# Score masks written into PSUM by ScalarE and VectorE for five groups, in place of a mask matmul

**Profile.** How to read it: one execution, slowest core, us unless ns; L and a number is a source line. 1 busy time by engine, 2 the same in 40 slices (tenths; PEclk the granted TensorE clock), 3 DMA queues, 4 the chain that set the end, 5 groups by cost and what they waited for, 6 DMA issues and landing times.

```text
span 188.2 us, 4236 instructions
## 1 busy us (share of the span) xinstructions
PE 181.1 (96%) x1569; PEld 163.7 (87%) x1569; DVE 115.3 (61%) x278; ACT 111.0 (59%) x382; POOL 83.5 (44%) x79
## 2 busy tenths in 40 slices
PE   7899999999999999998899999999999999999991
PEld 2588887899988888987799999999899999999991
DVE  0745664600266777788847778887457556655653
ACT  3155885166487766668859342675947665865700
POOL 1038859498023333335541034223315758394600
PEclk9999999999999999999999999999999999999997
DMA  5999917756500000029210048899019899321324
GB/s 180 361 408 414 354 26 212 165 138 260 186 5 0 0 3 0 5 51 386 81 73 26 0 158 290 288 388 349 2 22 347 253 340 373 75 28 17 72 78 129
DMA packets 18203, 30.79 MB, mean 164 GB/s; under 512 B 1630, under 2 KB 13621, under 8 KB 18091
## 3 DMA queue, kind: packets, MB, share of 16 engines
q1 hardware_dynamic: 16848, 28.77, 45.3%
q0 software_dynamic: 672, 0.59, 2.4%
q10 hardware_dynamic: 664, 1.18, 1.8%
HBM read 26.31 MB, written 1.80 MB: 149 GB/s over the span
## 4 chain that ended last, share of the span: by engine, by line
PE 79%; ACT 8%; DVE 5%; DMA 4%; issue 1%; DVEq 0%; SPq 0%; ACTq 0%
PE bank L1327 15%; PE bank L1343 12%; PE bank L1061 12%; PE bank L1163 8%; ACT e_sb L536 7%; PE bank L1035 7%; PE bank L1206 4%; DMA patches_sb<-patches 4%; PE bank L1143 3%; PE bank L1126 2%; DVE neg_max L742 2%; PE bank L1018 2%; PE bank L984 2%; PE bank L1114 1%; PE bank L1354 1%; PE bank L990 1%
## 5 line engine op out<-in xcount | busy, mean ns | idle before, releaser
L536 ACT ACTIVATE e_sb<-bank,neg_max 111x111 f32<-111x111 f32 (+1 forms) x96 | 31.7, 354 | 13.3 <-DVE neg_max L742 13.3
L392 POOL TENSOR_TENSOR e_sb<-e_sb,row_inv 111x444 f32<-111x444 f32 (+1 forms) x24 | 20.1, 845 | 35.9 <-DVE row_inv L761 35.9
L1327 PE MATMUL bank<-xe_sb,w 128*128 128x93 f32 x256 | 29.8, 275 | 0.2 <-issue 0.2
L1327 PEld LDWEIGHTS bank<-xe_sb,w 128*128 128x128 f32 x256 | 29.2, 192 | 0.5 <-issue 0.4
L424 POOL TENSOR_TENSOR w_lo<-w,w_hi 128x1024 fp32r<-128x1024 f32 x8 | 21.3, 2666 | 9.3 <-ACT w_hi L599 5.9
L599 ACT ACTIVATE w_hi<-w 128x1024 fp32r<-128x1024 f32 x16 | 16.0, 1050 | 9.7 <-PE bank L1343 9.7
L1061 PE MATMUL bank<-lnT_hi,w_hi 128*128 128x296 f32 x64 | 20.7, 324 | 0.2 <-DVE kT_sb L775 0.2
L536 ACT ACTIVATION_READ_ACCUMULATOR e_sb<-bank,neg_max 111x1 f32 (+1 forms) x96 | 20.8, 217 | 0.0
L640 ACT ACTIVATE bank<-bank,b_sb 128x93 f32<-128x93 f32 x64 | 15.8, 313 | 6.0 <-PE bank L1327 6.0
L1061 PE MATMUL bank<-lnT_hi,wqk_lo 128*128 128x296 f32 x64 | 19.2, 299 | 0.0
L1061 PE MATMUL bank<-lnT_lo,w_hi 128*128 128x296 f32 x64 | 19.0, 298 | 0.0
(11 more groups left out here) (161 smaller groups left out, 455.1 us busy)
## 6 DMA issues: line engine op xcount, KB each, us to landing
w<-w SPq DMA_DIRECT2D x16, 1024.0 KB, 7.4
patches_sb<-patches SPq DMA_DIRECT2D x4, 384.0 KB, 8.0
w_raw<-wv SPq DMA_DIRECT2D x1, 1024.0 KB, 10.8
w_raw<-wq SPq DMA_DIRECT2D x1, 1024.0 KB, 13.5
w_raw<-wk SPq DMA_DIRECT2D x1, 1024.0 KB, 16.2
wo_sb<-wo SPq DMA_DIRECT2D x1, 1024.0 KB, 18.5
wT_sb<-wT ACTq DMA_DIRECT2D x2, 384.0 KB, 5.2
b_sb<-b SPq DMA_DIRECT2D x1, 744.0 KB
```

The source lines that it names most:

```text
L392: pool.tensor_tensor(e, e, row_inv[0:n, g % 2, b, :].unsqueeze(2).to_broadcast([n, 4, n]), ALU.mult).then_inc(norm_ready, 1)
L536: act.activation(e_sb[0:n, g % 2, b, j, 0:n], score_bank(g, b)[0:n, j * W3:j * W3 + n], ACT.Exp, bias=neg_max[0:n, g % 2, b, j:j + 1], acc ...
L1327: last = mm(bank[UP_BANKS[q]][:, k * CAP:(k + 1) * CAP], w1_sb[e][:, c, hc * 128:(hc + 1) * 128], xe_sb[:, c, e, :], start=c == 0, stop=c ...
```

**Starting point.**

- time, median of 3: 189.76 us (189.5 to 189.79)
- profiled execution: its time, its span: 190.04 us, 188.2 us
- TensorE matmuls busy: 181.1 us, 96%
- VectorE busy: 115.3 us, 61%
- ScalarE busy: 111.0 us, 59%
- GpSimd busy: 83.5 us, 44%
- mask matmuls (L1109): 20, first at 52.0 us, last at 91.4 us, 392 ns each by the records

**Task.**

```python
scores = jnp.einsum('bhid,bhjd->bhij', Q, K)
band = (jnp.abs(diff) <= half * DIL) & (diff % DIL == 0)      # all true for 37 tokens
columns = jnp.where(band[None, None], scores, jnp.float32(0.0))
attn = jax.nn.softmax(columns, axis=-1)
out = attn @ V
```

**Change tried.** For groups 3 to 7 the mask matmuls go. Bank 0 of group s+2 gets its mask from ScalarE at the end of step s, bank 1 from VectorE, both by a copy out of SBUF of a constant 111x111, repeated four times; all score matmuls of these groups then add to what lies in the bank. Groups 1, 2 and 8 to 10 keep the matmul.

```diff
+        MASK_WRITTEN = [3, 4, 5, 6, 7]
...
 # ScalarE
+            def write_mask(g):
+                if g in MASK_WRITTEN:
+                    act.wait_ge(exp_ready, 8 * (g - 2) + 4)
+                    act.activation(score_bank(g, 0)[0:W3, 0:4 * W3].rearrange("p (j n) -> p j n", j=4), other_images,
+                                   ACT.Copy).then_inc(mask_ready[0], 1)
             for step in range(NG):
                 exps(step, 0)
                 if 2 <= step < WO_STEP:
                     copy_oT(step - 2)
                 exps(step, 1)
+                write_mask(step + 2)
...
 # VectorE
+            def write_mask(g):
+                if g in MASK_WRITTEN:
+                    dve.wait_ge(exp_ready, 8 * (g - 1))
+                    dve.tensor_copy(score_bank(g, 1)[0:W3, 0:4 * W3].rearrange("p (j n) -> p j n", j=4), other_images)                       .then_inc(mask_ready[1], 1)
...
                     if early_max(step + 1):
                         row_max(step + 1, 0)
                     inverse_sums(step, 1)
+                    write_mask(step + 2)
                     late_qk(late_unit(step, 2))
...
 # TensorE, scores(g)
-                    if g >= 2:
+                    if g in MASK_WRITTEN:
+                        pe.wait_ge(mask_ready[b], MASK_WRITTEN.index(g) + 1)
+                    elif g >= 2:
                         pe.wait_ge(exp_ready, 8 * (g - 2) + 4 * (b + 1))
-                    if masked:
+                    if masked and g not in MASK_WRITTEN:
                         mm(score_bank(g, b)[0:n, 0:4 * W3], maskL[rows, :], maskR[rows, :, :].rearrange("p j n -> p (j n)"),
                            start=True, stop=False)
...
-                                  kT_sb[rows, 4 * o + j, s:s + n], start=not masked, stop=j == 3 or not masked)
+                                  kT_sb[rows, 4 * o + j, s:s + n], start=not masked, stop=j == 3 or not masked,
+                                  skip_group_check=g in MASK_WRITTEN)
```

More of the change, by code:

```diff
@@ L33 @@
 SPLIT = 2
-C_ID, C_TRI, C_ONE, C_SLOT, C_EXP, C_ML, C_MR, C_EPS, C_TOK, C_SPARE, C_END = 0, 128, 256, 384, 480, 488, 600, 712, 720, 730, 736
+C_ID, C_TRI, C_ONE, C_SLOT, C_EXP, C_ML, C_MR, C_EPS, C_TOK, C_SPARE, C_MASK, C_END = 0, 128, 256, 384, 480, 488, 600, 712, 720, 730, 736, 848
 NEAR = 2
@@ L184, in build @@
         spare = const_sb[:, C_SPARE:C_SPARE + 1]
+        other_images = const_sb[0:W3, C_MASK:C_MASK + W3].unsqueeze(1).to_broadcast([W3, 4, W3])
         def sems(names):
@@ L200, in build @@
         sums_in = [sem(f"sums_in{i}") for i in range(3)]
+        mask_ready = [sem(f"mask_ready{b}") for b in range(2)]
         v_grouped, wT_hi_ready, wT_lo_ready, split_hi_ready, split_lo0_ready, split_lo_ready = sems(
@@ L1402, in constants @@
             c[row, C_MR:C_MR + W3][mine] = 0.0
+        c[mine, C_MASK:C_MASK + W3] = -BIG
+        c[mine, C_MASK:C_MASK + W3][:, mine] = 0.0
     sel = np.zeros((EMB_ROWS, IMAGES, SEQ), np.float32)
```

**Outcome.** Run time stayed within half a per cent, up by 0.29%.

The change makes the kernel a little slower: 190.37 us (median of 8 runs, 190.15 to 190.69) against 189.85 us before (8 runs, 189.5 to 190.06), a ratio of 1.0029 with a 95% interval of 1.002 to 1.0039. That is 0.52 us.

What follows compares the result with a forecast made beforehand. The prediction took a loop through VectorE and TensorE to bind, with 0.28 us of slack a step. VectorE's mask copies add 0.9 us in steps 2 to 4 and 1.0 us at steps 1 and 5: 1.9 us more, 191.6 us, range 190.2 to 192.5.

Steps and rivals of the forecast that it cites:

- the five terms: VectorE's mask copies at the ends of steps 1 to 5: 0.5 us each for 1 and 5, about 0.3 us each between.
- the copy of step 1 at 0.5 us: End of step 1: VectorE's mask copy stands ahead of the k copy on the chain and adds 0.5 us.
- ScalarE's copies at nothing: One 111x444 copy a step on ScalarE, which waits for row maxima there and has room, so no time was charged.
- 0.3 us each for steps 2 to 4: VectorE's mask copy of 0.57 us less 0.28 us of slack lengthens each of these steps by about 0.3 us, 0.9 us.
- The loop: Waits through VectorE and TensorE together, from one copy of the transposes to the next, said to make the step of 4.83 us.
- almost without a gap: VectorE said to work so from the copy of the transposes at 65.38 to the k copy's end at 68.34, 2.96 us.
- the 0.28 us behind it: Between the k copy's end at 68.34 and the next projection unit at 68.62, taken as the step's only slack.
- 0.5 us at step 5: End of step 5: VectorE's mask copy stands ahead of the row maximum at 76.86 on the chain and adds 0.5 us.
- nothing gives the delay back: Behind the delays at the ends of steps 1 and 5 TensorE works without a pause to the end, so none is recovered.
- 1.65 us of work taken from TensorE: Five pairs of mask matmuls go, each said to add 0.33 us to the chain through TensorE.
- the rival end of 188.1 us: VectorE's copy fits into its gaps and TensorE's steps shrink by 0.33 us five times; faster by over 0.2% had chance 0.16.

**Why the prediction was right about the direction and wrong about the size.**

The prediction was 191.6 us, a loss of about 1.9 us: 0.5 us each for VectorE's mask copies at the end of steps 1 and 5, 0.3 us each for those of steps 2 to 4, and nothing given back. Measured were 190.37 us against 189.85 us, a loss of 0.52 us. The time lies just inside the stated range of 190.2 to 192.5 us, but by luck: of the five terms only that of step 1 came out. In the traces the copy of step 1 cost 0.54 us, that of step 2 nothing (its step gave back 0.14 us), the copies of steps 3, 4 and 5 cost 0.09, 0.11 and 0.09 us, and step 7 gave back 0.13 us: 0.56 us in all.

**The main cause of the measured 0.5 us is VectorE's mask copy at the end of step 1.** There VectorE waits for the last exponential, and then its q copy, row maximum and k copy follow in program order, with TensorE waiting for the k copy. The mask copy was put first in that row. From VectorE's reciprocal behind the last exponential to TensorE's next projection unit it is 2.13 us with the copy and was 1.60 us without. With that one copy taken back, and the other nine left, the kernel took 189.95 us against 189.75 us before (ratio 1.0009, 0.9999 to 1.0018). With the masks of group 3 alone written, which puts only this VectorE copy and one ScalarE copy in, it took 190.15 us (ratio 1.0024, 1.0015 to 1.0033), most of the loss of the whole change (1.0029).

**Right: slower, and the copy of step 1 at 0.5 us.** The prediction saw that the k copy there lies on the chain of waits, and the trace shows 0.54 us. It was also right to put ScalarE's copies at nothing: with them alone the kernel took 189.74 us against 189.75 us.

**Wrong in size: 0.3 us each for steps 2 to 4, 0.9 us in all.** The loop was the right one: copy of the transposes, k copy, second projection unit and its q copy, next copy of the transposes. In the trace of after TensorE waits for the k copy in it. But the prediction took VectorE to be working "almost without a gap" up to the k copy and set only the 0.28 us behind it against the copy. In fact the k copy also waited for TensorE's first unit. Two rows of the timeline of before, VectorE's row maximum and the last matmul of that unit:

```profile
67.11 0.59 DVE L742 TENSOR_REDUCE neg_max<-bank 111x4 f32<-111x444 f32 x1
67.48 0.30 PE L1061 MATMUL bank<-lnT_hi,wqk_lo 128*128 128x296 f32 x1
```

The k copy started at 67.81 us, 0.03 us behind the end of that matmul and 0.70 us after the row maximum. In the trace of after it starts 0.52 us after the row maximum (67.55 to 68.07), with that unit already done at 67.58. That 0.18 us was slack too. Of the 0.28 us behind the k copy 0.04 us stays in the trace of after, so 0.24 us was slack. And the copy is 0.51 us from start to start, not the 0.57 us of half a record that covers two. 0.51 less 0.18 less 0.24 is 0.09 us: the stretch from the copy of the transposes to the start of the second unit grew from 3.24 us to 3.34 us, and the copies of steps 3 and 4 lengthened their steps by 0.09 and 0.11 us. The copy of step 2 cost nothing at all. There the k copy had waited 0.39 us for TensorE:

```profile
62.99 0.52 DVE L775 TENSOR_SCALAR kT_sb<-bank,bqk_sb 128x296 f32<-128x296 f32 x1 [0.39 <-PE bank L1061]
```

With the whole change it still ends 0.16 us ahead of the second unit (63.57 to 63.73), and the step became 0.14 us shorter. With the copy of step 1 alone undone, where group 3 keeps one mask matmul, the same step took 4.84 us, as before.

**Wrong: 0.5 us at step 5.** The prediction saw that the chain of before ran through the row maximum of step 6, which stands behind this copy, and charged the whole copy. But TensorE did not hang on it. The chain of before leads from it, by the exponentials, to the second copy of the transposes at 80.40 us, and the pair of copies there ran at its usual pace (79.87 us to the reciprocal at 80.93, 1.06 us, as from 65.38 to 66.44). After, the exponentials of step 6 start 1.12 us later, counted from the first late k copy, and the copies of the transposes of step 7 only 0.56 us later. The chain of after leads through the k copy's loop there once more, and the copy cost 0.09 us.

**Wrong: nothing gives the delay back.** The shorter scores of groups 3 and 7 gave 0.14 us and 0.13 us back, in the two steps in which TensorE didn't wait for VectorE's copies. From step 7 to the output projection nothing was given back, as predicted.

**Wrong, and hidden by the others: 1.65 us of work taken from TensorE, and with it the rival end of 188.1 us.** The prediction took the 0.33 us that a pair of mask matmuls adds to the chain for what its removal saves. Without masks at all in these groups, and with no copies, the kernel took 189.02 us against 189.75 us before (ratio 0.9967, 0.9954 to 0.998). The score matmuls take 0.96 us when no mask matmul runs ahead of them, and 0.78 us behind a pair, so a pair is worth 0.15 us. So 188.1 us could not be reached, and the most that the change could win is 0.6 to 0.7 us. The copies cost 1.23 us by the traces (42.56 us with them against 41.33 us with neither copies nor masks, from the first late k copy to the output projection), and in the run with ScalarE's copies alone their share is nothing.

What within the score matmuls takes the other 0.18 us was not isolated. Whether the mask copy of step 1 would cost less behind the k copy was not run.

**What to carry to other kernels.**

A share on the chain is not what a removal saves: see what the next instruction takes once it stands first, or leave the work out and time it. When work moves to an engine with idle time, price it step by step: here, of five equal copies, one cost 0.54 us, one nothing, and three about 0.1 us each, by what each stood ahead of. All slack in a loop counts, also a wait inside it that the records show only as a longer distance between two starts.

**What the runs showed of the hardware.**

Of two bf16 mask matmuls of 64 rows each, the second is all but free: 1.11 us for both and the scores, 1.10 us for one and the scores, 0.96 us for none. Score matmuls added up on a mask that ScalarE or VectorE had written took as long (0.96 us) as those of the run without masks, which begin a new sum. VectorE's copy of 111x444 fp32 into PSUM has the pace of its copies out of PSUM: 0.51 us from start to start, against 1.07 us for the two copies of the transposes (65.30 to 66.37).
